# Reordering of work at nine places of a macaron block (FFN, attention, FFN) in fp32r on one core

**Trace summary.** How to read it: one execution, slowest core, us unless ns; L and a number is a source line. 1 busy time by engine, 2 the same in 40 slices (tenths; PEclk the granted TensorE clock), 3 DMA queues, 4 the chain that set the end, 5 groups by cost and what they waited for, 6 DMA issues and landing times. The chain is left out here.

```text
span 873.9 us, 10731 instructions
## 1 busy us (share of the span) xinstructions
PE 837.0 (96%) x4040; PEld 679.3 (78%) x4040; DVE 483.1 (55%) x799; ACT 270.1 (31%) x463; POOL 244.9 (28%) x199
## 2 busy tenths in 40 slices
PE   5799999998999999999999889899999999999998
PEld 4477778886878888788888778688887878888776
DVE  6576754643945544454866695445435834344452
ACT  3333332453411121251574583122112512112121
POOL 5344331552210533122045463042500201001100
PEclk9999999999999999999999899999999999999999
DMA  5667656985384544144035046844534154454221
GB/s 133 217 203 232 205 188 215 366 304 219 124 302 150 168 127 142 53 152 132 15 97 192 0 147 209 320 150 140 165 114 163 55 181 165 136 169 129 56 96 49
DMA packets 72127, 139.36 MB, mean 159 GB/s; under 512 B 25532, under 2 KB 36460, under 8 KB 66956
## 3 DMA queue, kind: packets, MB, share of 16 engines
q1 hardware_dynamic: 70764, 136.91, 46.7%
q10 hardware_dynamic: 1152, 1.36, 0.5%
q0 software_dynamic: 160, 0.42, 0.2%
HBM read 100.54 MB, written 37.95 MB: 158 GB/s over the span
## 5 line engine op out<-in xcount | busy, mean ns | idle before, releaser
L707 PE MATMUL ps<-blk,ring 128*128 128x512 f32 (+1 forms) x1386 | 321.8, 390 | 6.4 <-DMA ring<-wsaved 3.9
L707 PEld LDWEIGHTS ps<-blk,ring 128*128 128x128 f32 (+1 forms) x1386 | 256.4, 185 | 65.9 <-DMA ring<-wsaved 4.8
L714 PE MATMUL ps<-wd,hT 128*128 128x512 f32 (+1 forms) x1056 | 251.4, 392 | 3.3 <-DVE hT L1577 3.2
L714 PEld LDWEIGHTS ps<-wd,hT 128*128 128x128 f32 (+1 forms) x1056 | 196.6, 188 | 46.7 <-DVE hT L1577 4.5
L2093 POOL TENSOR_TENSOR h<-h,u 128x512 f32<-128x512 f32 (+1 forms) x33 | 42.7, 1294 | 332.5 <-ACT h L1334 332.5
L714 PE MATMUL ps<-xT,wp 128*128 128x512 f32 x480 | 115.8, 396 | 0.9 <-POOL wp L2051 0.7
L714 PEld LDWEIGHTS ps<-xT,wp 128*128 128x128 f32 x480 | 88.4, 188 | 22.5 <-issue 2.0
L1580 DVE TENSOR_TENSOR u<-ps,p1s 128x512 f32<-128x512 f32 (+1 forms) x66 | 45.4, 688 | 103.5 <-PE ps L707 103.5
L1334 ACT ACTIVATE h<-h 128x512 f32<-128x512 f32 (+1 forms) x33 | 20.9, 632 | 176.9 <-DVE h L1580 176.9
L1580 DVE TENSOR_TENSOR u<-ps,u 128x512 f32<-128x512 f32 (+1 forms) x66 | 45.6, 691 | 24.4 <-PE ps L707 23.3
L1580 DVE TENSOR_TENSOR h<-ps,p1s 128x512 f32<-128x512 f32 (+1 forms) x33 | 22.8, 691 | 65.1 <-PE ps L707 65.1
(11 more groups left out here) (124 smaller groups left out, 879.0 us busy)
## 6 DMA issues: line engine op xcount, KB each, us to landing
ring<-wsaved SPq DMA_DIRECT2D x30, 1024.0 KB, 5.1
ring<-wsaved SPq DMA_DIRECT2D x33, 768.0 KB, 4.4
wsaved<-wp SPq DMA_DIRECT2D x10, 1024.0 KB, 4.6
stream<-xres SPq DMA_DIRECT2D x32, 256.0 KB, 2.2
xn<-stream SPq DMA_DIRECT2D x8, 1024.0 KB, 6.5
xres<-stream SPq DMA_DIRECT2D x32, 256.0 KB, 3.5
wfull<-wf SPq DMA_DIRECT2D x20, 256.0 KB, 3.0
wsaved<-wp SPq DMA_DIRECT2D x10, 512.0 KB, 3.0
```

Of the source, the lines that this page charges most:

```text
L707: mm = pe.matmul(ps[0:w, bank, :], ring[:, slot, which, a, kt, 0:w], blk[:, which, b, kt, :], start=not onto and kt == 0 and n == 0, stop= ...
L714: mm = pe.matmul(bank_ap, lhs(a), rhs(b), start=first and n == 0, stop=last and n == 2)
```

**Starting point.**

| what | value |
|---|---|
| time, 3 runs | median 876.21 us (874.83 to 878.74) |
| profiled execution | 875.67 us, its span 873.9 us |
| PE busy | 837.0 us, 96% of the span, 4040 matmuls |
| PE weight loads | 679.3 us, 78% (they overlap the matmuls) |
| DVE / ACT / POOL busy | 483.1 / 270.1 / 244.9 us |
| DMA | 139.36 MB, mean 159 GB/s |
| pair 0's products and bottom | until about 236 us of the span |
| pair 1 and its bottom | 236 to 406 us |
| attention | 406 to 534 us |
| pair 2 and its bottom | 534 to 704 us |
| pair 3 and its bottom | 704 to 874 us |

**Computes.**

```python
def _L0_ffn_ref(x, ...):                      # 4-bit GPTQ weights, 512 -> 1376 -> 512
    Wg, Wu, Wd = (_dequant(...) for gate, up, down)
    h = silu(xf @ Wg) * (xf @ Wu)
    return h @ Wd

def _L0_attn_ref(x, Wqkv, bqkv, Wo, bo):      # one head of width 128
    q, k, v = split(x @ Wqkv + bqkv)
    attn = softmax(q @ k.T / sqrt(d))
    return (attn @ v) @ Wo + bo

x = L0_attn_x                                 # (2, 1024, 512) float32
x = x + 0.5 * _L0_ffn_ref(_layernorm(x), ...)
x = x + _L0_attn_ref(_layernorm(x), ...)
x = x + 0.5 * _L0_ffn_ref(_layernorm(x), ...) # the same weights again
```

**Modification.** It reorders work; the arithmetic stays, and no matmul is added or taken away. 1. In the first block of pairs 1 and 3, P5 moves behind P7 (pair 2 had this order already). 2. In pair 0's bottom, the rows of block 2 use another `hT` slot (the one of block 0 in place of the one that shares memory with the last whole weights), and the rows of blocks 1 and 2 are made ahead of the last weight blocks on ACT and DVE. 3. In batch 1 of attention, scores 2 and 3 run ahead of the second turn of probabilities; the first maxima run ahead of layer norm 9's statistics; layer norm 9 is applied by POOL and ACT in halves; some copies and low parts change places. 4. The load of pair 2's block 0 gets a first part of its own (P1 and P2 with semaphore `d_ahead`). 5. In pairs 2 and 3, SyncE issues the next block's load ahead of the residual and row loads, and the first part of every pair's third block waits for P5 instead of P2. 6. Low parts of the sums S3 and S4 are made later in `bottom` and in batch 1's heads.

```diff
@@ block loads (SyncE)
+        def h_slot(e):
+            return e % 3 if e < NT + 2 else (0, 2, 1)[e % 3]
+        def h_slot_free(e):
+            return e - 1 if e == NT + 2 else e - 2
...
+                if n == NT:
+                    chip = ring[:, slot_of(n), 0:2, :, :, :]
+                    sp.dma_start(as_kept(i, chip), kept(i, slice(0, 2))).then_inc(d_ahead, 16)
-                for part, parts in enumerate((slice(0, 4), slice(4, 7))):
-                    if n == NT + 2 and part == 0:
+                for part, parts in enumerate((slice(2 if n == NT else 0, 4), slice(4, 7))):
+                    if (n - 2) % NT == 0 and part == 0:
                         sp.wait_ge(s_P5, n - 1)
...
-                load_residual(2 * q + 4, src, (q % 2) * SEQ)
                 for n in range(ordinal(q, 0), ordinal(q, NT)):
+                    if n + 2 < (PAIRS - 1) * NT:
+                        load_block(n + 2)
+                    if n == ordinal(q, 0):
+                        load_residual(2 * q + 4, src, (q % 2) * SEQ)
                     if n == NT:
                         sp.wait_ge(s_turn, turned(2, A12, 1))
                         stored(6)
                         load_rows(10, src, SEQ)
+                    if n == NT + 1:
                         stored(7)
                         load_rows(11, src, SEQ + ROWS)
-                    if n + 2 < (PAIRS - 1) * NT:
-                        load_block(n + 2)
@@ TensorE
             def product_1(q, i):
-                pe.wait_ge(d_ring[slot_of(n)][0], 16 * (n // 2 + 1))
+                if n == NT:
+                    pe.wait_ge(d_ahead, 16)
+                else:
+                    pe.wait_ge(d_ring[slot_of(n)][0], 16 * (n // 2 + 1))
...
                     product_1(q, i)
                     product_6(q, i)
-                    product_5(q, i)
+                    if i:
+                        product_5(q, i)
                     product_2(q, i)
                     product_7(q, i)
                     if i:
                         top_down(q, i - 1)
+                    else:
+                        product_5(q, i)
                     product_4(q, i)
...
                     qkv_product(a, 0)
                     turn_p(b, 0)
+                    score(b, 2)
+                    score(b, 3)
                     turn_p(b, 1)
             def later_heads():
-                score(1, 2)
-                score(1, 3)
@@ ScalarE
+                    if i == NT - 1:
+                        act.wait_ge(s_t13, NT - 1)
+                        act.wait_ge(s_t24, 2 * (NT - 1))
+                        plain_hi(1, 1)
                     if i:
                         t_blocks_hi(i - 1)
...
-                act.wait_ge(s_t13, NT - 1)
-                act.wait_ge(s_t24, 2 * (NT - 1))
-                plain_hi(1, 1)
+                plain_hi(1, 2)
                 t_blocks_hi(NT - 1)
...
                 exp(1, 0)
                 exp(1, 1)
+                p_hi(1, 0)
                 qk_hi(3, 0, qT)
-                p_hi(1, 0)
+                exp(1, 2)
                 p_hi(1, 1)
                 v_hi(3)
-                exp(1, 2)
+                ln_apply(9, (2, 3))
                 heads_hi(1, 0)
...
+                scaled(1, 0)
                 p_hi(1, 3)
-                scaled(1, 0)
@@ VectorE
+                    if i == NT - 1:
+                        plain_lo(1, 1)
                     if i:
                         first_blocks_lo(i - 1)
                     first_blocks(i)
...
-                plain_lo(1, 1)
+                plain_lo(1, 2)
                 first_blocks_lo(NT - 1)
...
                             x_sum(q + 1, S2, kt)
+                        if i == at_ + 3:
                             x_lo(q + 1, A11, kt)
-                        if i == at_ + 3:
                             x_lo(q + 1, A22, kt)
                             x_sum(q + 1, S4, kt)
                             x_lo(q + 1, A12, kt)
+                        if at_ < NT and i == min(at_ + 4, NT - 1):
                             sum_lo(q + 1, S3, kt)
                             sum_lo(q + 1, S4, kt)
...
-                maximum(1, 2)
                 maximum(1, 3)
                 heads_out(1, 0)
...
-                sum_lo(2, S3, 0)
-                sum_lo(2, S3, 1)
                 heads_out(1, 2)
...
                 x_sum(2, S4, 1)
+                sum_lo(2, S3, 0)
+                sum_lo(2, S3, 1)
                 heads_out(1, 3)
...
+                    maximum(b, 0)
+                    maximum(b, 1)
                     ln_stats(t)
                     ln_var(t)
-                    maximum(b, 0)
-                    maximum(b, 1)
+                    p_lo(b, 0)
                     qk_lo(a, 0, qT)
-                    p_lo(b, 0)
+                    maximum(b, 2)
+                    ln_shift(t)
                     p_lo(b, 1)
...
+            sum_lo(2, S4, 0)
             up_bottom(NT)
-            sum_lo(2, S4, 0)
             sum_lo(2, S4, 1)
@@ GpSimd
-                    ln_apply(9)
+                    ln_apply(9, (0, 1))
```

More of the change, by code:

```diff
@@ L255, in macaron @@
         d_kept = [sem(f"d_kept{n}") for n in range(NT)]
+        d_ahead = sem("d_ahead")
         d_ring = [[sem(f"d_ring{n}{part}") for part in range(2)] for n in range(2)]
@@ L743, in down @@
                         bottom_bank_free(q, r)
-                    mm = passes(ps[:, down_bank(q, half, r), :], lambda h: hT[0:w, e % 3, h, r * P:(r + 1) * P],
+                    mm = passes(ps[:, down_bank(q, half, r), :], lambda h: hT[0:w, h_slot(e), h, r * P:(r + 1) * P],
                                 lambda h: wd[0:w, i, h, :], i == 0, i == NT - 1)
@@ L1219, in ln_apply @@
             def ln_apply(t, tiles=range(RT)):
-                act.wait_ge(s_nmr, {0: 1, 2: 2, 3: 3, 8: 4}[t])
+                act.wait_ge(s_nmr, {0: 1, 2: 2, 3: 3, 8: 4, 9: 5}[t])
                 for r in tiles:
@@ L1252, in plain_hi @@
                 if e >= 3:
-                    act.wait_ge(s_down, e - 2)
-                copy(hT[0:w, e % 3, 0, :], hidden(i)[0:w, :] if half else hs[0:w, i % 2, :]).then_inc(s_hhi, 1)
+                    act.wait_ge(s_down, h_slot_free(e))
+                copy(hT[0:w, h_slot(e), 0, :], hidden(i)[0:w, :] if half else hs[0:w, i % 2, :]).then_inc(s_hhi, 1)
             def plain_top():
@@ L1340, in top_hi @@
                     act.wait_ge(s_down, e - 2)
-                copy(hT[0:w, e % 3, 0, :], u2[0:w, n % 2, :]).then_inc(s_hhi, 1)
+                copy(hT[0:w, h_slot(e), 0, :], u2[0:w, n % 2, :]).then_inc(s_hhi, 1)
             def bottom_hi(q, i):
@@ L1349, in bottom_hi @@
                 act.wait_ge(s_down, e - 2)
-                copy(hT[0:w, e % 3, 0, :], hidden(i)[0:w, :]).then_inc(s_hhi, 1)
+                copy(hT[0:w, h_slot(e), 0, :], hidden(i)[0:w, :]).then_inc(s_hhi, 1)
             def pair(q, first=0):
@@ L1371, in bottom @@
                 for i in range(2, NT):
-                    bottom_hi(q, i)
+                    if q or i > 2:
+                        bottom_hi(q, i)
                     if q == 1:
@@ L1685, in plain_lo @@
                 dve.wait_ge(s_hhi, e + 1)
-                minus(hT[0:w, e % 3, 1, :], hidden(i)[0:w, :] if half else hs[0:w, i % 2, :], f32(hT[0:w, e % 3, 0, :]))\
+                minus(hT[0:w, h_slot(e), 1, :], hidden(i)[0:w, :] if half else hs[0:w, i % 2, :], f32(hT[0:w, h_slot(e), 0, :]))\
                     .then_inc(s_hlo, 1)
@@ L1787, in top_lo @@
                 dve.wait_ge(s_hhi, e + 1)
-                minus(hT[0:w, e % 3, 1, :], u2[0:w, n % 2, :], f32(hT[0:w, e % 3, 0, :])).then_inc(s_hlo, 1)
+                minus(hT[0:w, h_slot(e), 1, :], u2[0:w, n % 2, :], f32(hT[0:w, h_slot(e), 0, :])).then_inc(s_hlo, 1)
             def bottom_lo(q, i):
@@ L1795, in bottom_lo @@
                 dve.wait_ge(s_hhi, e + 1)
-                minus(hT[0:w, e % 3, 1, :], hidden(i)[0:w, :], f32(hT[0:w, e % 3, 0, :])).then_inc(s_hlo, 1)
+                minus(hT[0:w, h_slot(e), 1, :], hidden(i)[0:w, :], f32(hT[0:w, h_slot(e), 0, :])).then_inc(s_hlo, 1)
             def residual(q, half):
@@ L1830, in bottom @@
                 for i in range(2, NT):
-                    bottom_lo(q, i)
+                    if q or i > 2:
+                        bottom_lo(q, i)
                     if i == 2:
```

**Forecast.** TensorE was taken to bound the kernel, 837.0 of 873.9 us busy. Idle terms summed to 15.1 us, less about 2 us for new waits left 13 us: 863.2 us predicted, range 859.5 to 868.5.

**After the run.** The edit saved 1.5% of the run time.

The changed kernel takes 864.16 us, median of 4 runs (862.96 to 864.5), beside 876.67 us for the kernel before on the same chip: a ratio of 0.9845, 95% interval 0.9828 to 0.9863. It is 12.5 us faster. Its profiled execution took 863.93 us, the span 862.1 us.

What follows compares the result with a forecast made beforehand.

Steps and rivals of the forecast that it cites:

- Idle time on TensorE counts one for one: Whole kernel: the gain is the sum of TensorE's idle pieces the change aims at, 15.1 us before the deduction.
- Pair 0's bottom, 2.0 us: Pair 0's bottom: of two waits for hT, 2.5 us, the new slot and order clear about 2.0 us.
- P5 between P7 and P4, 1.8 us: First blocks, P4 behind P7: placing P5 between them covers both waits for u, 1.8 us.
- Batch 1's head, 3.9 us of stalls and 2.4 us of low clock: Batch 1 of attention: waits for exponentials and pT, 1.6 and 2.3 us, go; 2.4 us of low clock come back.
- The clock term: Batch 1, behind the stalls: granted clock 0.62 for 6.3 us; at full clock about 3.9 us, so 2.4 us back.
- The load of pair 2's block 2, 3.1 us: Ring wait in pair 2: the load issued some 8 us earlier is there in time, 3.1 us saved.
- the way to 879 us: Pair 2's start: ring and row loads collide, 5 us stall, clock drop, batch 1's low clock kept; slower chance 0.02.
- Small waits: Split first load saves perhaps 0.5 us of ring waits; the waits for blk and the third hT, 0.7 us each, go.
- The 0.7 us for blk: TensorE's wait for blk goes, 0.7 us saved.
- the last hT wait: Pair 2's bottom: third hT wait, 0.7 us, goes because DVE makes the rows before A11's low part.
- The allowance, 2 us for new waits: Attention and pair 2's start: about 2 us off for new waits, from less ring load time and crowded DVE and ACT.

**Why the prediction was right in its sum, and where one term was wrong.**

**The main cause.** The kernel got 12.5 us faster (876.67 to 864.16 us) because TensorE, the busiest engine, stopped waiting for other engines and for loads. Behind the start of the kernel it waited 14 times for 15.6 us before, and 5 times for 5.7 us after, with the same 4040 matmuls; 3.64 us of the 5.7 are one new wait. The largest single piece is the order in which SyncE issues the block loads: with this order alone put back in pairs 2 and 3, the kernel is 5.5 us slower (869.63 us), with a 3.75 us wait for the ring and half clock behind it. Pair 0's hidden rows and P5 behind P7 are worth 3.3 us together (867.56 against 864.27 us with both undone). With the reordering of batch 1 undone the kernel took 865.49 us, so that part is worth only 1.3 us by the medians and 2.9 us by the traces. The rest, about 2 us, was not taken apart.

**Idle time on TensorE counts one for one.** Nearly right. The forecast took the gain to be the sum of TensorE's idle pieces. Undoing the parts ahead of attention brought back 2.5 us of waits for hT and 1.8 us for u, where the changed kernel keeps 0.7 us for hT; that is 3.6 us of idle time for 3.3 us by the medians and 4.5 us between start times. The start times say that a wait costs more than its idle time: waits of 0.88, 0.94 and 3.06 us went, and their stretches got shorter by 1.12, 1.22 and 3.39 us. Over the kernel 9 waits fewer, 9.9 us, and 0.7 us less of low clock stand against 13.1 us between start times, about 0.3 us more for each wait. The other limit is a stall that hangs on a load: with batch 1's reordering undone, TensorE reached that stall 3.1 us earlier than in the kernel before, but the statistics that wait for a row load started only 1.3 us earlier, and the stall grew from 1.62 to 3.41 us.

**Pair 0's bottom, 2.0 us.** Right: 2.07 us between its first bottom product and pair 1's first product. One wait of 0.74 us stays, ahead of the fourth block, whose slot shares memory with the last whole weights, as forecast.

**P5 between P7 and P4, 1.8 us.** Right, and the forecast was a little low: 1.12 us in pair 1's first block and 1.22 us in pair 3's. The 0.88 and 0.94 us waits went away.

**Batch 1's head, 3.9 us of stalls and 2.4 us of low clock.** This is the step that failed. That stretch gave 1.15 us, not 6.3. The stall ahead of the first turn of probabilities, 1.62 us, went with the maxima ahead of layer norm 9's statistics, as forecast. For the second stall the forecast reasoned that scores 2 and 3 would fill the gap ahead of the second turn of probabilities, and they do. But they had filled another gap before, the one ahead of the first product with v. That product needs the high and low parts of probability block 1 and of v, all made after the second turn. With the scores moved, TensorE has nothing there, and waits 3.64 us for v; the mean granted clock behind it is 0.62 (first 0.50, then 1.00, the levels of 1.2 and 2.4 GHz), and the product takes 4.63 us instead of 3.04. A filler of 2.85 us, from start to start, did not hide two gaps. The forecast counted the gap that got the filler and not the one that lost it.

Half of the new wait is a second effect. ScalarE was also given the exponential of score block 2 ahead of the high part of probability block 1. That exponential waits for its maximum and so for a score just made; ScalarE stood idle for 2.79 us ahead of it, and started the high part 2.56 us behind the start of the second turn. Moving this one instruction behind the high parts brought that down to 0.63 us and gave 861.16 us: the wait fell to 1.87 us and the clock stayed at full. Putting the scores back as well, with the maximum of block 2 behind v's low part, gave 859.67 us: one wait of 1.60 us, full clock. That is 4.5 us more than the change as made; between start times the stretch is 3.5 us shorter, so this part then gives 4.7 of the forecast's 6.3 us.

**The clock term.** Right in kind. The low clock came behind the stall: it stayed with a stall of 3.64 us, and it went when the stall was cut to 1.87 or 1.60 us. The Trainium skill, "TensorE: Matmul & The Clock Gate", section "HAM oscillation — how this bites in real kernels", describes this shape: a wait between groups of matmuls makes the next group start slowed. The trace of the changed kernel agrees, with 0.62 behind 3.64 us of waiting; not every wait had this effect, as the clock was 1.00 behind 3.06 us of waiting in the kernel before.

**The load of pair 2's block 2, 3.1 us.** Right: the stretch with this wait took 12.24 us instead of 15.63, and no wait for the ring is left. The collision of ring and row loads at pair 2's start, which the forecast named as the way to 879 us, did not come. The cause was the place in SyncE's list: with the old order back, four residual loads, the last two of which wait there for stores to land, and two row loads stand ahead of the block load, which is issued at 539.35 us and waited for until 549.34. With the new order it is issued 8.5 us earlier, counted from pair 2's first product. The Trainium skill, "DMA: Bandwidth & Descriptors", section "Queues, rings and completion order", says that on each DMA engine descriptors are consumed in ring order. No run here isolates it: the block load of the kernel before, behind residual and row loads, took 10.49 us to land, where the median of its kind took 5.1, but in the changed kernel, ahead of them, it took 9.8 us. So the gain came from the earlier issue and not from a shorter flight.

**Small waits.** The load split in two with its own semaphore, the first scaled output and the shifted low parts were put at 0.5 us up to pair 2's P1, and that stretch gave 1.97 us: waits of 0.87 us for the ring, 0.67 us for oT and 0.45 us for osb all went, of which the forecast had named only the first. The 0.7 us for blk and the 0.7 us for the last hT wait came as forecast (0.67 and 1.01 us in their stretches). The first scaled output was undone together with the rest of batch 1's reordering, and the way from the first turn behind the product with v to P1 stayed at 24.50 us, so it gave nothing to this stretch; the other pieces were not run by themselves.

**The allowance, 2 us for new waits.** Too small, and covered by luck. It was meant for a shorter time of the second ring load at pair 2's start, where nothing new appeared, and for fuller lists of VectorE and ScalarE, which is the kind of wait that appeared in batch 1. But that wait cost 3.64 us and 1.6 us of low clock behind it. All in all batch 1 gave 5.1 us less than its terms, and the other stretches gave 3.1 us more than theirs: 1.5 us up to pair 2's P1, 0.5 us for P5, 0.3 us each for the block load and the last hT wait, and 0.5 us in stretches without a term. The difference of 2 us is by chance the allowance. That a forecast of 13 us met a measured 12.5 us is therefore no proof of its parts.

**What to carry to other kernels.**

When independent work on the bottleneck engine is moved into a gap, look at what it hid where it stood, and count the gap that is opened with the gap that is closed. In the list of a helper engine, an instruction that waits for something just started should not stand ahead of one whose input is ready sooner, and in a DMA issuer's list the load that the bottleneck needs next goes ahead of loads that are needed late. Shortening the work ahead of a late transfer can turn its wait longer: here from 3.06 to 3.75 us for the block load in its old order, and from 1.62 to 3.41 us for the stall that hangs on a row load. So the late transfer is best mended in the same change.

**What the runs showed of the hardware.**

The price of a stall was not its length. Ahead of pair 2's block 2 a stall of 3.06 us was followed by full clock (30 products in 6.97 us), and one of 3.75 us at the same place, in the kernel with the old load order, by a granted clock of 0.50 over 3.7 us (the same products in 9.5 us): 0.7 us more of waiting cost 3.2 us in all. In batch 1 two stalls of 1.62 and 2.28 us with eight short transposes between them were followed by a mean of 0.62 over 6.3 us; single stalls of 1.87 and 1.60 us left it at 1.00.

The clock did not always fall inside the stall. With batch 1's reordering undone it was still 1.00 through a stall of 3.41 us and the eight transposes behind it, and 0.50 in the next stall of 2.28 us. At each of these places it fell to half and came back to full; a figure between the two is the mean of a stretch that holds both.

The flight of a block load hardly changed with its place ahead of or behind the residual loads: 9.8, 9.95 and 10.49 us to landing for the same block in three kernels, where the median of its kind is 5.1 us.
